# One more constant product behind each score tile, ahead of the first weighted sum of two attentions

## The chip, the cores and the metric

The kernel runs on one core of one Trainium2 chip. The metric is the device time of one execution in microseconds. Three timed runs and one profiled execution of the kernel before are given. The engines are TensorE (PE in the rows), VectorE (DVE), ScalarE (ACT), GpSimd (POOL) and SyncE (SP); each works through its own list of instructions in the order of that list and meets the others at semaphores. "Granted clock" is the share of TensorE's full clock that the chip allowed in a stretch: 1.00 is 2.4 GHz, 0.50 is 1.2 GHz.

## The reference, cut to what matters

Two layers. Each normalises x, computes an attention s and a feed-forward gate g, and adds s times silu(g). Two causal softmax attentions are in it: the narrow one (16 heads of 16, inside layer 0's feed-forward block, which then goes on to a mixture of experts) and the wide one (16 heads of 32, layer 1).

```python
# layer 0, inside the block that makes the gate: T = 2048 rows in 2 batches, 16 heads of 16
scores = jnp.einsum('bqhd,bkhd->bhqk', q, k) / math.sqrt(hd)
scores = jnp.where(causal, scores, jnp.asarray(-1000000000.0, scores.dtype))
probs = jax.nn.softmax(scores, axis=-1)
attn = jnp.einsum('bhqk,bkhd->bqhd', probs, v).reshape(Bb, Tt, d) @ Wproj
...
# layer 1: 16 heads, real and imaginary halves of 16 each
scores = (jnp.einsum('bhnd,bhmd->bhnm', q_r, k_r) + jnp.einsum('bhnd,bhmd->bhnm', q_i, k_i)) / jnp.sqrt(jnp.float32(hd))
scores = jnp.where(causal[None, None], scores, -jnp.inf)
probs = jax.nn.softmax(scores, axis=-1)
out_r = jnp.einsum('bhnm,bhmd->bhnd', probs, v_r)
...
x = x + s * g
```

## The kernel before, in words

The program runs one stage after the other: a first projection (to about 256 us), the narrow attention (`narrow_attention`, 260 to 1048 us), routing and experts and a second projection (to about 1755 us), the wide attention (`wide_attention`, to the end, with the output projection as its tail).

Both attentions treat 8 groups of 4 heads, and in each group 4 units of 512 queries. Unit 0 needs 512 keys, unit 1 1024, and so on; the first group takes its units in the order 0, 1, 2, 3. For a unit the work is:

- Score tiles (`score_tile`; S in the order tables): 128 queries of one head against up to 512 keys, into one of three banks `s`. VectorE takes the row maximum of each (`part`), and frees the bank (`item_free`). On the diagonal block of keys the narrow attention adds the mask on TensorE by two products of 64 rows (line 376), while the wide one adds it on VectorE (line 831). Tiles below the diagonal are 512 columns wide and go to line 369 or 895 without a mask.
- When all tiles of a unit have been scored, VectorE makes the shift from the maxima; TensorE transposes it (T, lines 419 and 933); VectorE copies it to `strip`, and SyncE's DMAs write it as two more rows under the queries.
- Key tiles (`key_tile`; P): the scores again, keys on the partitions, with the shift inside the product, into a bank `st`. ScalarE takes the exponential into `probs`. In the narrow attention one key tile holds two heads (lines 388 and 396), in the wide one a single head (lines 903 and 907).
- Weighted sums (V): four products of values by `probs` into the accumulator `acc` (lines 448 and 959). The first one of a unit begins with `start`, which overwrites what is in the bank. The wide attention also sums `probs` (line 972, with GpSimd's additions at line 779).

In the narrow attention the four heads of a group lie two and two on partitions 0 to 63 and 64 to 127 (`narrow_rows`): a score tile uses 48 rows and its mask 64 rows of one half, alternately by head; the wide attention has one head on 96 rows (98 with the shift).

The order is written out by hand: NARROW_ORDER and WIDE_ORDER are strings of S, P, V (and M in the wide one, for the sums), from which the schedule makes one list of events, and each engine walks the same list. TensorE thus does exactly what the string says. Up to the first V the narrow string holds 51 S, of which one is the transpose of unit 0's shift, and 6 P; the wide one 49 S with one such transpose, and 11 P. TensorE may run three score tiles ahead of VectorE (`S_SLOTS`), and two (narrow) or three (wide) key tiles ahead of ScalarE.

`quads` counts the weighted sums that TensorE has issued. `C["ident16"]` and `C["mask_qk"]` are constants of 128 x 128 bf16, made in the first stage.

Of the kernel before, what the change touches and what calls it, by code (L numbers as in the profile page):

```python
# [13 lines left out]
P = 128  # L14
# [150 lines left out]
def narrow_attention(nc, tag, C, q_hi, q_lo, k_hi, k_lo, v, out, q_first, k_first, first_ld, masks, A, heads, kv_sum, kvd, X):  # L165
# [17 lines left out]
    with Ctx(nc, tag, reuse=True) as c:  # L183
# [13 lines left out]
        acc_ps = c.ps("acc", [P, QB])  # L197
# [91 lines left out]
        @block.scalar  # L289
        def _(act):  # L290
            n, evicted = 0, 0

            def evict(unit):
                act.wait_ge(pv_done, quads_done[unit])
                if evicted >= 2:
                    act.wait_ge(stored[evicted % 2], evicted // 2 * 16)
                act.activation(otile[:, evicted % 2, :], acc_ps[:, :], ACT.Copy).then_inc(out_ready, 1)

            for ev in body:
                if ev[0] == "EV":  # L300
                    evict(ev[1])
                    evicted += 1
                if ev[0] != "ST":
                    continue
                _, (g, u), kc, p = ev
                off = max(0, kc - 4 * u) * P
                quad = n // st_parts
                if quad >= RING and p == 0:
                    act.wait_ge(pv_done, quad - RING + 1)
                act.wait_ge(st_ready, n + 1)  # L310
                act.activation(probs[:, quad % RING, heads_down * p:heads_down * (p + 1), off:QB],  # L311
                               st_ps[n % st_slots][:, :, off:QB],
                               ACT.Exp, scale=EXP_SCALE).then_inc(exp_done, 1)
                n += 1
# [44 lines left out]
        @block.tensor  # L359
        def _(pe):  # L360
            def score_tile(ev, n):
                _, (g, u), qt, h, j, width = ev
                q0 = u * QB + qt * P
                diagonal = j == u
                place = s_ps[n % S_SLOTS]
                if n >= S_SLOTS:
                    pe.wait_ge(item_free, n - S_SLOTS + 1)
                rows = slice(base(h), base(h) + K)
                mm = pe.matmul(place[:, 0:width], QT[g % 2][rows, h // heads_down, q0:q0 + P],  # L369
                               KT[g % 2][rows, h // heads_down, j * QB:j * QB + width],  # L370
                               start=True, stop=not diagonal)
                if diagonal:
                    rows = slice(base(h), base(h) + 64)
                    for half in range(2):
                        wide = slice(64 * (1 - half), 64 * (1 - half) + P)
                        mm = pe.matmul(place[:, width - P:width], ident_wide[rows, wide],
                                       mask_wide[rows, wide], start=False, stop=half == 1)
                mm.then_inc(item_ready, 1)

            def key_tile(ev, n):  # L380
                _, (g, u), kc, p = ev
                off = max(0, kc - 4 * u) * P
                diagonal = kc >= 4 * u
                place = st_ps[n % st_slots]
                heads = range(heads_down * p, heads_down * (p + 1))
                for y, h in enumerate(heads):
                    rows = slice(base(h), base(h) + K + 2)
                    mm = pe.matmul(place[:, y, off:QB], KT[g % 2][rows, h // heads_down, kc * P:(kc + 1) * P],  # L388
                                   QT[g % 2][rows, h // heads_down, u * QB + off:(u + 1) * QB],
                                   start=True, stop=not diagonal)  # L390
                if diagonal:
                    for half in range(2):
                        for y, h in enumerate(heads):
                            rows = slice(base(h), base(h) + 64)
                            wide = slice(64 * (1 - half), 64 * (1 - half) + P)
                            mm = pe.matmul(place[:, y, off:off + P], ident_wide[rows, wide],  # L396
                                           back_wide[rows, wide], start=False, stop=half == 1)
                mm.then_inc(st_ready, 1)

            pe.wait_ge(C["const_ready"], C["const_count"])  # L400
            pe.wait_ge(masks.ready, 6)
            n = pairs = quads = 0
            loaded, valued = {0}, set()
            pe.wait_ge(first_ld, FIRST_LOADS)
            for ev in body:
                g = ev[1][0]
                if ev[0] == "S":
                    if g not in loaded:
                        loaded.add(g)
                        pe.wait_ge(qk_ld[g % 2], QK_LOADS * (g // 2 + g % 2))  # L410
                    score_tile(ev, n)
                    n += 1
                elif ev[0] == "T":
                    t = place_of[ev[1]]
                    pe.wait_ge(item_free, n - S_SLOTS + 1)
                    pe.wait_ge(shift_ready, t + 1)
                    rows = s_ps[n % S_SLOTS][0:2 * HG, 0:QB // 2].bitcast(F16)
                    for qt in range(4):
                        mm = pe.transpose(rows[:, qt * P:(qt + 1) * P],
                                          shift[:, t % 2, qt * HG:(qt + 1) * HG, :]  # L420
                                          .rearrange("p h two -> p (h two)"),
                                          C["ident_f16"][:, :])
                    mm.then_inc(item_ready, 1)
                    n += 1
                elif ev[0] == "ST":
                    _, (g, u), kc, p = ev
                    if kc == 0 and p == 0:
                        if g == 1:
                            pe.wait_ge(const_ld, HG * 16)
                        pe.wait_ge(row_ready[place_of[ev[1]] % 2], 16 * HG * (place_of[ev[1]] // 2 + 1))  # L430
                    if pairs >= st_slots:
                        pe.wait_ge(exp_done, pairs - st_slots + 1)
                    key_tile(ev, pairs)
                    pairs += 1
                elif ev[0] == "PV":
                    _, (g, u), kc = ev
                    off = max(0, kc - 4 * u) * P
                    last = kc == 4 * u + 3
                    if kc == 0 and place_of[ev[1]]:
                        pe.wait_ge(out_ready, place_of[ev[1]])  # L440
                    if ev[1] == units[0]:
                        pe.wait_ge(first_v, 16)
                    elif g not in valued:
                        valued.add(g)
                        pe.wait_ge(v_ld[g % 2], 16 * (g // 2 + 1))
                    pe.wait_ge(exp_done, st_parts * (quads + 1))
                    for h in range(HG):
                        mm = pe.matmul(acc_ps[32 * h:32 * h + 32, off:QB],  # L448
                                       V[g % 2][:, kc, 32 * h:32 * h + 32], probs[:, quads % RING, h, off:QB],
                                       start=kc == 0, stop=last)  # L450
                    mm.then_inc(pv_done, 1)
                    quads += 1
# [182 lines left out]
def wide_attention(nc, tag, C, q_hi, q_lo, k_hi, k_lo, v, out, W, carried, turned, share, x_all, g_all, result):  # L635
# [21 lines left out]
    with Ctx(nc, tag) as c:  # L657
# [13 lines left out]
        acc_ps = c.ps("acc", [P, QB])  # L671
# [216 lines left out]
        def _(pe):  # L888
            def score_tile(ev, n):
                _, (g, u), qt, h, j, width = ev  # L890
                q0 = u * QB + qt * P
                place = s_ps[n % S_SLOTS]
                if n >= S_SLOTS:
                    pe.wait_ge(item_free, n - S_SLOTS + 1)
                pe.matmul(place[:, 0:width], QT[g % 2][0:K, h, q0:q0 + P],  # L895
                          KT[g % 2][0:K, h, j * QB:j * QB + width], start=True, stop=True).then_inc(item_ready, 1)
# [21 lines left out]
            for ev in body:  # L918
# [3 lines left out]
                if ev[0] == "S":  # L922
# [2 lines left out]
                        pe.wait_ge(qk_ld[g % 2], QK_LOADS * loads(g))  # L925
                    score_tile(ev, n)
                    n += 1
                elif ev[0] == "T":
                    t = place_of[ev[1]]
                    pe.wait_ge(item_free, max(n - S_SLOTS + 1, shifted[ev[1]]))  # L930
# [18 lines left out]
                elif ev[0] == "PV":  # L949
# [8 lines left out]
                    for h in range(HG):  # L958
                        mm = pe.matmul(acc_ps[32 * h:32 * h + 32, off:QB],  # L959
                                       V[g % 2][:, kc, 32 * h:32 * h + 32], probs[:, slots.slot[quads], h, off:QB],  # L960
                                       start=kc == 0, stop=kc == 4 * u + 3)
                    mm.then_inc(pv_done, 1)
                    quads += 1
                elif ev[0] == "SM":
# [6 lines left out]
                    for h in range(HG):  # L971
                        mm = pe.matmul(sum_ps[32 * h:32 * h + 32, off:QB], C["ones32"][:, :],  # L972
                                       probs[:, slots.slot[slots.first[totals]], h, off:QB],
                                       start=kc == 0, stop=kc == steps_of(u) - (slots.last[totals] - slots.first[totals]) - 1)
# [3 lines left out]
            for s, k, half in OUTPUTS:  # L978
# [4 lines left out]
                for y in range(2):  # L983
                    t = 2 * half + y
                    for g in range(4):
                        mm = pe.matmul(place[:, y * D:(y + 1) * D], carried.a[k][:, g, t * P:(t + 1) * P], carried.w[:, g, :],  # L986
                                       start=g == 0, stop=g == 3)
# [2065 lines left out]
```

## Time and profile before

| | us |
|---|---|
| three timed runs | 2771.80, 2784.95, 2997.43 |
| their median | 2784.95 |
| the profiled execution | 2774.08 |
| its span, first to last instruction | 2772.3 |
| narrow attention, first score tile to first weighted sum | 260.21 to 286.24 |
| wide attention, first score tile to first weighted sum | 1757.76 to 1784.03 |

Times in the rows are us from the span's start, durations of one instruction are ns where a column says so. A matmul's duration holds a fixed latency that the next one overlaps, so the distance between starts, not the duration, tells the pace. In the view by windows each stretch has its length, then busy us (and number of instructions begun) of the engines, then the granted clock of TensorE.

### The profile page before, as it was taken

The page shows a single profiled execution, that of the slowest core. Times are in us where ns is not written, and L with a number is a line of the kernel's source. Part 1 is how long each engine was busy: PE and PEld are TensorE (multiplying, and loading weights), DVE is VectorE, ACT ScalarE, POOL GpSimd, SP SyncE. Part 2 cuts the span into 40 slices and gives each one's busy share as a digit, 9 for nine tenths or more (in the row PEclk, how much of TensorE's full clock was granted, in tenths as well). Part 3 has the DMA queues.
Part 4 walks back from the last instruction along what each step waited for, and adds up shares of the span by engine and source line. Part 5 has one row for each costly group of instructions (what it writes and reads, how often), then busy time and mean ns, then how long its engine had stood idle before and what let it go on. Part 6 is the DMA issues. An engine that isn't in the chain of part 4 may idle for free. (4 is left out here: it accounts for less than half of the span.)

```text
span 2772.3 us, 48909 instructions
## 1 busy us (share of the span) xinstructions
PE 2598.7 (94%) x19041; PEld 1236.6 (45%) x19041; DVE 2259.9 (82%) x4726; ACT 1598.1 (58%) x2599; POOL 998.8 (36%) x542
## 2 busy tenths in 40 slices
PE   7998999999999997699999798899999999999999
PEld 4665333333333335466666554333333333333337
DVE  7987999999999977688886687698888888878753
ACT  3543467777777785444443465356666666666660
POOL 1000001101110110321200430168888878889890
PEclk9998799999999998799999999899999999999999
DMA  4242212320332124332220478312020320302203
GB/s 141 68 107 81 50 19 54 71 55 21 67 71 47 29 60 123 76 99 90 96 79 27 138 216 227 91 40 70 9 70 13 73 70 9 70 18 68 77 9 129
DMA packets 143719, 203.06 MB, mean 73 GB/s; under 512 B 14480, under 2 KB 110176, under 8 KB 140528
## 3 DMA queue, kind: packets, MB, share of 16 engines
q1 hardware_dynamic: 133072, 175.34, 23.3%
q0 software_dynamic: 9056, 24.59, 4.1%
q8 instruction: 150, 2.46, 0.4%
q14 instruction: 81, 0.66, 0.1%
q10 hardware_dynamic: 1360, 0.01, 0.0%
HBM read 123.34 MB, written 76.02 MB: 72 GB/s over the span
## 5 line engine op out<-in xcount | busy, mean ns | idle before, releaser
L779 POOL TENSOR_TENSOR at_probs<-at_probs 128x2048 f32<-128x2048 f32 (+3 forms) x205 | 726.5, 3549 | 153.6 <-PE at_acc L959 137.4
L816 ACT ACTIVATE at_probs<-at_st 128x512 f32<-128x512 f32 (+3 forms) x1280 | 588.0, 540 | 335.6 <-PE at_st L903 180.3
L330 DVE TENSOR_REDUCE at_part<-at_s 128x1 f32<-128x512 f32 (+3 forms) x1280 | 688.3, 601 | 48.1 <-PE at_s L369 20.4
L311 ACT ACTIVATE at_probs<-at_st 128x1024 f32<-128x1024 f32 (+3 forms) x640 | 542.1, 898 | 239.8 <-PE at_st L396 137.9
L837 DVE TENSOR_REDUCE at_part<-at_s 128x1 f32<-128x512 f32 x768 | 501.4, 683 | 83.2 <-PE at_s L895 79.9
L831 DVE CUSTOM_DVE_ANT_0 at_s<-at_s,at_later 128x384 f32<-128x384 f32 (+3 forms) x512 | 247.8, 497 | 74.4 <-PE at_s L895 67.5
L448 PE MATMUL at_acc<-at_probs,at_v 128*32 128x512 f32 (+3 forms) x2560 | 304.7, 553 | 0.1
L895 PE MATMUL at_s<-all_k,all_q 96*128 96x512 f16 (+3 forms) x640 | 209.2, 362 | 9.4 <-PEq L43 4.8
L903 PE MATMUL at_st<-all_q,all_k 98*128 98x512 f16 (+3 forms) x640 | 204.2, 352 | 4.4 <-DMA all_q<-at_strip 4.1
L903 PE MATMUL at_st<-at_qT,at_kT 98*128 98x512 f16 (+3 forms) x640 | 201.7, 351 | 4.3 <-DMA at_qT<-at_strip 4.3
L369 PE MATMUL at_s<-lin_k_first,lin_q_first 48*128 48x512 f16 (+3 forms) x640 | 189.4, 376 | 15.5 <-DVE at_part L330 7.9
L895 PE MATMUL at_s<-at_kT,at_qT 96*128 96x512 f16 (+3 forms) x640 | 203.7, 349 | 0.0
L2463 PE MATMUL ex_bank<-lin_w,ex_hT 128*128 128x256 f16 x1536 | 177.9, 279 | 19.5 <-issue 19.4
L1730 POOL DMA_DIRECT2D att_sums<-att x28 | 14.5, 525 | 494.7 <-DMA att<-at_otile 494.7
L369 PE MATMUL at_s<-at_kT,at_qT 48*128 48x512 f16 (+3 forms) x640 | 173.2, 355 | 9.4 <-DVE at_part L330 7.5
L2450 PE MATMUL ex_bank<-ex_xT,lin_w 128*128 128x512 f16 x768 | 172.9, 385 | 9.1 <-issue 5.7
L2336 ACT ACTIVATE ex_h<-ex_bank,ex_b,lin_back 128x512 f32<-128x512 f32 x128 | 98.8, 777 | 139.1 <-PE ex_bank L2450 129.0
L2463 PEld LDWEIGHTS ex_bank<-lin_w,ex_hT 128*128 128x128 f16 x1536 | 153.0, 100 | 44.9 <-issue 22.8
L388 PE MATMUL at_st<-lin_q_first,lin_k_first 50*128 50x512 f16 (+3 forms) x640 | 146.6, 362 | 5.3 <-ACT at_probs L311 2.8
L388 PE MATMUL at_st<-at_qT,at_kT 50*128 50x512 f16 (+3 forms) x640 | 132.1, 349 | 6.2 <-ACT at_probs L311 2.7
L959 PE MATMUL at_acc<-at_probs,all_v 128*32 128x512 f32 (+3 forms) x1280 | 136.4, 535 | 0.0
L959 PE MATMUL at_acc<-at_probs,at_v 128*32 128x512 f32 (+3 forms) x1280 | 133.7, 534 | 0.0
(378 smaller groups left out, 3923.5 us busy)
## 6 DMA issues: line engine op xcount, KB each, us to landing
att<-at_otile SPq DMA_DIRECT2D x64, 256.0 KB, 2.1
lin_w_raw<-in_W SPq DMA_DIRECT2D x16, 1024.0 KB
at_v<-v SPq DMA_DIRECT2D x11, 1024.0 KB, 11.0
v<-pr_vt SPq DMA_DIRECT2D x32, 256.0 KB
exp_out<-ex_ot SPq DMA_DIRECT2D x32, 256.0 KB
v<-p_vt SPq DMA_DIRECT2D x32, 256.0 KB
p_xs<-in_x SPq DMA_DIRECT2D x8, 512.0 KB
qhi<-p_parts SPq DMA_DIRECT2D x8, 512.0 KB
```

Of the source, the lines that this page charges most:

```text
L311: act.activation(probs[:, quad % RING, heads_down * p:heads_down * (p + 1), off:QB], st_ps[n % st_slots][:, :, off:QB], ACT.Exp, scale=EXP ...
L330: dve.tensor_reduce(part[:, w % 2, qt * HG + h, j:j + 1], s_ps[n % S_SLOTS][:, 0:width], AX.X, ALU.max).then_inc(item_free, 1)
L369: mm = pe.matmul(place[:, 0:width], QT[g % 2][rows, h // heads_down, q0:q0 + P], KT[g % 2][rows, h // heads_down, j * QB:j * QB + width], ...
L388: mm = pe.matmul(place[:, y, off:QB], KT[g % 2][rows, h // heads_down, kc * P:(kc + 1) * P], QT[g % 2][rows, h // heads_down, u * QB + off ...
L448: mm = pe.matmul(acc_ps[32 * h:32 * h + 32, off:QB], V[g % 2][:, kc, 32 * h:32 * h + 32], probs[:, quads % RING, h, off:QB], start=kc == 0 ...
L779: pool.tensor_tensor(total, total, probs[:, slots.slot[quad], :, off:QB], ALU.add).then_inc(add_done, 1)
L816: act.activation(probs[:, slots.slot[quad], h, off:QB], st_ps[n % ST_SLOTS][:, off:QB], ACT.Exp, scale=EXP_SCALE).then_inc(exp_done, 1)
L837: dve.tensor_reduce(part[:, w % 2, qt * HG + h, j:j + 1], s_ps[n % S_SLOTS][:, 0:width], AX.X, ALU.max).then_inc(signal(i), 1)
L895: pe.matmul(place[:, 0:width], QT[g % 2][0:K, h, q0:q0 + P], KT[g % 2][0:K, h, j * QB:j * QB + width], start=True, stop=True).then_inc(ite ...
L903: mm = pe.matmul(place[:, off:QB], KT[g % 2][0:K + 2, h, kc * P:(kc + 1) * P], QT[g % 2][0:K + 2, h, u * QB + off:(u + 1) * QB], start=Tru ...
L959: mm = pe.matmul(acc_ps[32 * h:32 * h + 32, off:QB], V[g % 2][:, kc, 32 * h:32 * h + 32], probs[:, slots.slot[quads], h, off:QB], start=kc ...
L2463: mm = pe.matmul(d[:, t * D:(t + 1) * D], hT[cb][:, of_h, n, (2 * m + t) * P:(2 * m + t + 1) * P], w2[:, of_w, n, :], start=n == of_w == o ...
```

## The change

In both attentions, as long as no weighted sum has been issued, each score tile is followed on TensorE by one product of the two constants: 128 rows, 128 columns of weights (`ident16`), and `mask_qk` read twice as 256 moving columns, into the first 256 columns of the accumulator's bank. It waits for nothing and signals nothing.

```diff
@@ narrow_attention, TensorE's list @@
                     score_tile(ev, n)
                     n += 1
+                    if quads == 0:
+                        pe.matmul(acc_ps[:, 0:2 * P].rearrange("p (a b) -> p a b", a=2), C["ident16"][:, :],
+                                  C["mask_qk"][:, :].unsqueeze(1).to_broadcast([P, 2, P]), start=True, stop=True)
                 elif ev[0] == "T":
@@ wide_attention, TensorE's list @@
                     score_tile(ev, n)
                     n += 1
+                    if quads == 0:
+                        pe.matmul(acc_ps[:, 0:2 * P].rearrange("p (a b) -> p a b", a=2), C["ident16"][:, :],
+                                  C["mask_qk"][:, :].unsqueeze(1).to_broadcast([P, 2, P]), start=True, stop=True)
                 elif ev[0] == "T":
```

In the changed program the lines behind the first insertion stand 3 lower, those behind the second 6 lower.

TensorE's list at the first score tiles of the narrow attention (`s0` to `s2` are the three banks of score tiles, `acc` the accumulator), as a piece of the difference:

```order
 L369 MATMUL at0_s0<-lin_k_first,lin_q_first 128x128
 L376 MATMUL at0_s0<-lin_mask_wide,lin_ident_wide 128x128 x2
+L414 MATMUL at0_acc<-all_mask_qk,all_ident16 128x256
 L369 MATMUL at0_s1<-lin_k_first,lin_q_first 128x128
 L376 MATMUL at0_s1<-lin_mask_wide,lin_ident_wide 128x128 x2
+L414 MATMUL at0_acc<-all_mask_qk,all_ident16 128x256
```

Two score tiles of different heads, which followed each other directly, now have a 128-row product between them.

TensorE's list at the first key tiles of the narrow attention (`st0` and `st1` are their banks), before:

```order
L388 MATMUL at0_st0<-lin_q_first,lin_k_first 128x512 x2
L396 MATMUL at0_st0<-lin_back_wide,lin_ident_wide 128x128 x4
L369 MATMUL at0_s0<-lin_k_first,lin_q_first 128x512
L369 MATMUL at0_s1<-lin_k_first,lin_q_first 128x256
L376 MATMUL at0_s1<-lin_mask_wide,lin_ident_wide 128x128 x2
L388 MATMUL at0_st1<-lin_q_first,lin_k_first 128x512 x2
```

and the same stretch of the changed program:

```order
L388 MATMUL at0_st0<-lin_q_first,lin_k_first 128x512 x2
L396 MATMUL at0_st0<-lin_back_wide,lin_ident_wide 128x128 x4
L369 MATMUL at0_s0<-lin_k_first,lin_q_first 128x512
L414 MATMUL at0_acc<-all_mask_qk,all_ident16 128x256
L369 MATMUL at0_s1<-lin_k_first,lin_q_first 128x256
L376 MATMUL at0_s1<-lin_mask_wide,lin_ident_wide 128x128 x2
L414 MATMUL at0_acc<-all_mask_qk,all_ident16 128x256
L388 MATMUL at0_st1<-lin_q_first,lin_k_first 128x512 x2
```

A key tile's own products keep their places; the added product stands between a score tile and the key tile that follows it.

TensorE's list at the first score tiles of the wide attention, in the changed program; before, the rows of the score tiles stood there alone:

```order
L898 MATMUL at1_s0<-all_k,all_q 128x128
L932 MATMUL at1_acc<-all_mask_qk,all_ident16 128x256
L898 MATMUL at1_s1<-all_k,all_q 128x128
L932 MATMUL at1_acc<-all_mask_qk,all_ident16 128x256
L898 MATMUL at1_s2<-all_k,all_q 128x128
```

Nothing moved against another instruction; one row came in behind each score tile.

## Rows read from the trace of the kernel before

**Rows 1.** The page: busy us (share of the span) and instructions of each engine.

```profile
PE 2598.7 (94%) x19041; PEld 1236.6 (45%) x19041; DVE 2259.9 (82%) x4726; ACT 1598.1 (58%) x2599; POOL 998.8 (36%) x542
```

**Rows 2.** Windows: the bodies of the narrow and of the wide attention.

```profile
core 0: us, PE busy (x) PEld busy (x) DVE busy (x) ACT busy (x) POOL busy (x), PEclk, DMA share, GB/s
400.00:1048.00 648.00, 625.66 (x6296) 235.27 (x6292) 604.16 (x1169) 485.24 (x592) 80.65 (x120) 0.99 0.26 53
1860.00:2400.00 540.00, 537.56 (x3844) 196.01 (x3836) 460.26 (x1189) 352.47 (x758) 446.82 (x138) 1.00 0.20 49
```

**Rows 3.** Windows: the narrow attention's opening and what follows it.

```profile
256.00:260.20 4.20, 0.00 (x0) 0.02 (x1) 0.00 (x0) 0.00 (x0) 0.00 (x0) 0.86 0.63 207
260.20:268.00 7.80, 7.72 (x51) 3.88 (x52) 7.01 (x17) 0.00 (x0) 0.00 (x0) 0.50 0.16 39
268.00:274.40 6.40, 4.80 (x27) 2.17 (x27) 5.60 (x15) 0.00 (x0) 0.00 (x0) 0.50 0.02 5
274.40:286.20 11.80, 11.80 (x78) 6.37 (x77) 11.62 (x22) 4.67 (x6) 0.00 (x0) 0.50 0.22 67
286.20:289.80 3.60, 3.60 (x24) 1.08 (x23) 2.84 (x8) 0.28 (x2) 0.00 (x0) 0.50 0.00 0
289.80:296.60 6.80, 5.05 (x44) 1.87 (x43) 5.96 (x14) 2.90 (x5) 0.00 (x0) 1.00 0.46 77
296.60:313.60 17.00, 16.65 (x85) 4.82 (x85) 13.29 (x25) 6.12 (x7) 1.77 (x4) 0.50 0.82 158
```

**Rows 4.** Windows: the wide attention's opening.

```profile
1754.00:1757.70 3.70, 0.00 (x0) 0.00 (x0) 0.50 (x1) 1.18 (x2) 0.13 (x1) 0.97 0.60 160
1757.70:1766.90 9.20, 6.95 (x19) 1.84 (x19) 8.02 (x36) 1.16 (x1) 0.69 (x2) 0.50 0.02 5
1766.90:1774.00 7.10, 6.92 (x20) 1.85 (x20) 6.95 (x23) 0.00 (x0) 0.00 (x0) 0.50 0.01 2
1774.00:1781.40 7.40, 7.33 (x25) 3.09 (x24) 6.35 (x18) 3.14 (x6) 0.00 (x0) 0.50 0.00 0
1781.40:1784.00 2.60, 2.50 (x15) 0.98 (x13) 2.25 (x6) 1.98 (x6) 0.00 (x0) 1.00 0.00 0
```

**Rows 5.** Timeline of TensorE in the wide opening: start us, us.

```profile
1757.76 0.48 PE L895 MATMUL at_s<-all_k,all_q 96*128 96x128 f16 x3 [4.84 <-PEq L43]
...
1784.03 1.06 PE L959 MATMUL at_acc<-at_probs,all_v 128*32 128x512 f32 x8
```

**Rows 6.** Groups by form on TensorE, 260 to 286.2 us: line, names, shapes, count | busy, mean ns.

```profile
L369 PE MATMUL at_s<-lin_k_first,lin_q_first 48*128 48x512 f16 x26 | 13.7, 606 | 0.1
L376 PE MATMUL at_s<-lin_mask_wide,lin_ident_wide 64*128 64x128 bf16 x64 | 12.4, 310 | 0.0
...
L369 PE MATMUL at_s<-lin_k_first,lin_q_first 48*128 48x128 f16 x8 | 2.0, 285 | 5.9 <-PEq L43 4.8 <-DVE at_part L330 1.0
```

**Rows 7.** Timeline of TensorE in the narrow opening: start us, us.

```profile
260.21 0.30 PE L369 MATMUL at_s<-lin_k_first,lin_q_first 48*128 48x128 f16 x2 [4.82 <-PEq L43]
...
284.51 0.61 PE L369 MATMUL at_s<-lin_k_first,lin_q_first 48*128 48x512 f16 x1
284.52 0.42 PE L388 MATMUL at_st<-lin_q_first,lin_k_first 50*128 50x256 f16 x1
...
286.24 1.93 PE L448 MATMUL at_acc<-at_probs,at_v 128*32 128x512 f32 x8
```

**Rows 8.** Timeline of VectorE in the narrow opening: start us, us, count.

```profile
260.72 0.68 DVE L330 TENSOR_REDUCE at_part<-at_s 128x1 f32<-128x128 f32 x3 [4.86 <-PE at_s L376]
261.61 6.28 DVE L330 TENSOR_REDUCE at_part<-at_s 128x1 f32<-128x128 f32 x13 [0.20 <-PE at_s L376]
...
272.94 13.30 DVE L330 TENSOR_REDUCE at_part<-at_s 128x1 f32<-128x512 f32 x24 [0.30 <-PE at_s L369]
```

## The prediction

> **What bounds the kernel now.** I read the page first, then stages by windows, then the two openings that the change touches by windows, by groups and in order of time. The page has TensorE busy 94% of the span and VectorE 82% [rows 1]. In the body of the narrow attention TensorE is busy 625.66 of 648 us and VectorE 604.16; in that of the wide one TensorE has 537.56 of 540 [rows 2]. TensorE works through a list whose order is fixed, so what comes late to it in an opening arrives late at the end, unless a later gap takes it up; in these bodies there is little gap.
>
> The openings are another matter. In the narrow one (260.2 us, first score tile, to 286.2, first weighted sum) the granted clock is 0.50, that is 1.2 GHz, in every stretch [rows 3]. It fell while TensorE did nothing for 4.2 us ahead of the first tile, and stayed down for some 30 us in which TensorE's own row says 7.72 of 7.80 and 11.80 of 11.80 us busy. It rose only behind the first weighted sum, fell again after 289.8 to 296.6, where TensorE was busy 5.05 of 6.8 us, and stayed at 0.50 for 17 us more. In the wide opening it fell in the same kind of gap, stayed at 0.50 through score tiles and most of the first key tiles, and was back at 1.00 from 1781.4, before the first weighted sum at 1784.03 [rows 4, 5].
>
> Who ends last there? VectorE: busy 7.01 of 7.8, 5.60 of 6.4 and 11.62 of 11.8 us in the narrow opening [rows 3], 8.02 of 9.2, 6.95 of 7.1, 6.35 of 7.4 in the wide one [rows 4]. TensorE at half clock still keeps up with VectorE's maxima, with almost nothing to spare. So a faster clock alone has little to give in an opening, and more work at the slow clock has much to take.
>
> **What the change adds.** Nothing is removed and no wait is added. Behind each of the 50 score tiles ahead of the narrow attention's first weighted sum, and of the 48 ahead of the wide one's, stands one product of 128 rows x 128 columns with 256 columns moving. It writes columns of the accumulator's bank, which nobody reads before the first weighted sum overwrites it with start. No semaphore, DMA, or other engine's instruction moves.
>
> **Price of one product.** No such product is in the opening of before, so I take the step between widths. At 0.50 a 48-row tile of 512 columns shows 606 ns and one of 128 columns 285 ns [rows 6]: (606 - 285)/3 = 107 ns for 128 columns, the rest being fixed latency that the next product overlaps. Call 107 ns a block; at full clock it is half. A product of the change is two blocks: 0.21 us slow, 0.11 us fast. From both sides: 98 x 0.21 = 21 us if all stand on the path at the slow clock, nothing if all lie in waits for VectorE.
>
> **Narrow, clock down.** Score tiles use 48 or 64 rows, of one half of the array or the other, by head. The timeline shows what that gives now: a tile at 284.51 and a key product at 284.52 start together and run side by side [rows 7]. A 128-row product behind each tile needs both halves, so score tiles no longer run beside one another or beside key tiles, and TensorE's work goes in single file. The Trainium skill's page "TensorE: Matmul & The Clock Gate", section "Part 3: Packing small matmuls — row/col tiling", has it as a rule that small products in distinct row groups of the array run concurrently; rows 7 agree, and by that rule the change loses the concurrency, as I count here. If a 128-row product did not part its neighbours, the sum would be that of rival D.
>
> Unit 0, 16 tiles: widths 1 to 4 blocks, four of each, are 40 blocks; two masks each, 32; added products, 32: 104 blocks = 11.1 us. VectorE does these 16 in 7.2 us (260.72 to 267.89, three and thirteen rows [rows 8]). So TensorE now ends last, by some 3.9 us. From there to the first weighted sum are 34 tiles: 18 of 512 columns without masks (72 blocks), 16 with (40 + 32), 68 blocks of added products, 4 for the transposes, and six key tiles whose two heads do run side by side (6, 5 and 4 blocks, twice each: 30): 246 blocks = 26.3 us. Together 37.4 us at 1.2 GHz against the 26.0 us between 260.21 and 286.24 [rows 7]: **+11.4 us** if the clock stays down until the first weighted sum.
>
> **Narrow, clock up.** At 2.4 GHz the 350 blocks are 18.7 us and VectorE is the limit again. It was idle for 0.8 + 0.8 + 0.2 us of the three stretches [rows 3], 0.5 of it before the first tile came: the best is **-1.3 us**.
>
> Between these ends I have to choose when the clock rises. While only score tiles run it does not, I think: TensorE still does mostly half-height products there, now one after another, and the stretch at 296.6 to 313.6, where half-height tiles mix with 128-row sums, stayed at 0.50 for 17 us at 16.65 busy [rows 3]. Where key tiles fill both halves at once and the added products stand between, it may rise. From the first key tile on are 21 score tiles: 168 blocks = 17.9 us slow; VectorE does its row of 24 tiles in 13.30 us [rows 8], so 21 in 11.6. Rising at the first key tile saves 6.3, halfway some 3.2. I take halfway: +11.4 - 3.2 = **+8.2 us**, with -1.3 and +11.4 as the ends.
>
> **Wide.** Score tiles are 96 rows and carry no masks on TensorE, so they never ran side by side. Unit 0 is 40 + 32 = 72 blocks, 7.7 us slow, against 8.02 us busy of VectorE in that stretch [rows 4]: hidden, or 0.3 late at the first small tiles. TensorE then does nearly only wide work, so I expect the clock up from about 1771, not 1781.4. What that gives back is VectorE's idle time, 0.15 + 1.05 + 0.35 us in the three stretches to 1784.0 [rows 4], of which I take two thirds: -1.0 + 0.3 = **-0.7 us**. Ends: -1.5; and, with the clock down throughout, unit 1's 217 blocks (64 + 40 tiles, 64 added, 4 transposes, 45 key tiles) are 23.2 us from 1766.9, which is 1790.1 against 1784.0: +6.1.
>
> **Sum.** The profiled execution took 2774.08 us, 2772.3 of it span and 1.8 around. 2774.1 + 8.2 - 0.7 = 2781.6, say **2782**. The three timed runs were 2771.80, 2784.95 and 2997.43, median 2784.95, so the profiled one lies near the fast end and 11 us below that median; I keep its scale and let the range take in the spread. Behind the first weighted sum the same instructions follow, but the 17 us at 0.50 may come elsewhere, longer or not at all. At full clock that stretch would be VectorE's 13.29 us [rows 3], so one such stretch more or less is 3.7 us either way.
>
> **Rivals.**
> B, the clock comes up early in both openings. For it: TensorE gets one full-height product per tile from the first on, and the wide opening shows a rise with nothing but 96- to 128-row products ahead of it [rows 4]. Against: the narrow row, 11.80 of 11.80 busy, still at 0.50. Price: -1.3 - 1.5, and half of 3.7 off the later stretch: -4.6, 2769.5, say 2770. The Trainium skill, "TensorE: Matmul & The Clock Gate", "Part 1: The HAM clock gate", says the default is throttled and activity releases it; by that rule B is the outcome. The trace agrees only partly: a busy row of half-height products released nothing.
> C, the slow end: the clock stays down to the first weighted sum in both attentions. The added products then sit on TensorE's path all the way; it decides from the point where TensorE's single file is longer than VectorE's row, and in unit 1 of the wide attention that is so from the start: 23.2 us of blocks against 6.95 + 6.35 + 2.25 = 15.6 us of VectorE [rows 4]. +11.4 + 6.1, and one further slow stretch 3.7: 2795. For it: the 17 us at 0.50 with weighted sums in them; against: the wide rise at 1781.4.
> D, it does nothing: neighbours still run side by side and the added products fall into waits for VectorE. For it: TensorE was busy only 4.80 of 6.4 us at 268 to 274 [rows 3] and 6.95 of 9.2 in the wide opening [rows 4]; against: 11.80 of 11.80 after 274.4. It gives 2774.
>
> **Chances.** Forecast (narrow late, wide early) 0.50, B 0.22, D 0.15, C 0.13. The forecast's own range is +5.1 - 1.5 to +11.4 + 0.3, 2778 to 2786. For 8 in 10 I reach to B less a few us and to C: 2766 to 2796, which also holds the two near runs. About 2%, 56 us, is what a measurement of this kernel can tell from no change; every case lies within 22 us, so within 2% has 0.97, slower 0.02, faster 0.01.
>
> **What would show it.** Right: 50 rows of the added product in the narrow opening, most near 0.41 us; score tiles and key products no longer starting together; unit 0's row of maxima stretched from 7.2 to about 11 us with VectorE waiting for the masks' line; the first weighted sum some 34 us after the first tile, not 26; in the wide opening a clock of 1.00 by about 1771 and the first weighted sum up to 1.5 us earlier. Wrong: a clock of 1.00 within unit 0 of the narrow attention (then B), VectorE as busy as before with the clock down (then D), or 0.50 up to the wide opening's first weighted sum (then C).

## The result

The changed kernel took 2799.65 us (median of 10 runs, 2788.36 to 2809.63) against 2778.66 for the kernel before, measured again beside it (10 runs). The ratio is 1.0081, 95% interval 1.0062 to 1.0100: about 22 us slower. One run of the kernel before, 2997.43 us, fell in a slow state and is left out of the ratio. The prediction was 2782, range 2766 to 2796: the sign was right, the size was not, and the range was missed.

The profiled execution has a span of 2794.6 us, 22.3 longer than before. The page's row of engines:

```profile
PE 2622.9 (94%) x19139; PEld 1246.2 (45%) x19139; DVE 2263.4 (81%) x4726; ACT 1598.7 (57%) x2599; POOL 997.2 (36%) x542
```

98 more matmuls and as many weight loads than in [rows 1], and 24 us more of TensorE; the other engines do what they did. The narrow opening by windows (length, busy us of PE, PEld, DVE, ACT and POOL with counts, clock, DMA share, GB/s):

```profile
257.10:261.30 4.20, 0.00 (x0) 0.00 (x0) 0.00 (x0) 0.00 (x0) 0.00 (x0) 1.00 0.63 210
261.30:275.90 14.60, 14.57 (x64) 5.93 (x64) 7.27 (x16) 0.00 (x0) 0.00 (x0) 0.50 0.09 22
275.90:310.10 34.20, 34.20 (x145) 12.01 (x147) 21.69 (x42) 4.87 (x6) 0.00 (x0) 0.50 0.07 24
310.10:340.10 30.00, 29.60 (x164) 9.41 (x163) 22.69 (x43) 10.25 (x12) 1.78 (x4) 0.50 0.58 106
340.10:374.00 33.90, 31.38 (x264) 10.41 (x262) 33.55 (x64) 22.09 (x26) 0.00 (x0) 1.00 0.03 9
```

Unit 0's sixteen maxima now lie in a stretch of 14.6 us in which VectorE is busy for 7.27; before, VectorE had 7.01 of 7.8 [rows 3]. The clock is 0.50 through the whole opening and for 30 us behind it. TensorE's list in order of time, first tiles and last ones before the first weighted sum:

```profile
261.33 0.26 PE L369 MATMUL at_s<-lin_k_first,lin_q_first 48*128 48x128 f16 x1 [4.81 <-PEq L43]
...
262.07 0.28 PE L369 MATMUL at_s<-lin_k_first,lin_q_first 48*128 48x128 f16 x1
262.15 0.42 PE L376 MATMUL at_s<-lin_mask_wide,lin_ident_wide 64*128 64x128 bf16 x2
262.50 0.40 PE L414 MATMUL at_acc<-all_mask_qk,all_ident 128*128 128x256 bf16 x1
262.83 0.29 PE L369 MATMUL at_s<-lin_k_first,lin_q_first 48*128 48x128 f16 x1
...
310.06 1.93 PE L451 MATMUL at_acc<-at_probs,at_v 128*32 128x512 f32 x8
```

The first weighted sum came 48.7 us after the first tile, before 26.0 [rows 7]. The rhythm is read from the starts. Tile to next tile is 262.83 - 262.07 = 0.76 us, where five blocks of 107 ns (one of the tile, two masks, two of the added product) make 0.53. From the tile to the added product are 0.43 us with three blocks (0.32) of work; from the added product to the next tile 0.33 with two blocks (0.21). So 0.11 us stand ahead of the added product, and 0.11 more behind it. The weight loads, in the same view for PEld, show where:

```profile
262.08 0.22 PEld L376 LDWEIGHTS at_s<-lin_mask_wide,lin_ident_wide 64*128 64x128 bf16 x2
262.49 0.10 PEld L414 LDWEIGHTS at_acc<-all_mask_qk,all_ident 128*128 128x128 bf16 x1 [0.20 <-issue]
262.82 0.10 PEld L369 LDWEIGHTS at_s<-lin_k_first,lin_q_first 48*128 48x128 f16 x1 [0.22 <-issue]
```

The masks' loads start while the tile streams; the added product's load starts only when the masks are through, and the next tile's only when the added product is. The added product itself starts at 262.50, 0.01 us behind the start of its load, so by these records the 0.11 us lies ahead of both.

In the wide opening the clock went as follows:

```profile
1780.90:1787.30 6.40, 6.15 (x28) 3.67 (x29) 5.32 (x25) 1.11 (x1) 0.64 (x2) 0.52 0.02 5
1787.30:1790.70 3.40, 2.07 (x11) 0.67 (x10) 3.22 (x12) 0.00 (x0) 0.00 (x0) 0.97 0.00 0
1790.70:1793.80 3.10, 3.10 (x15) 1.35 (x14) 2.86 (x11) 0.00 (x0) 0.00 (x0) 0.50 0.00 0
1793.80:1806.30 12.50, 12.17 (x76) 5.33 (x75) 12.50 (x35) 5.04 (x11) 0.00 (x0) 0.99 0.01 3
```

It is up 6.4 us after the first tile, down again for 3.1 us, and up for good 13 us after the first tile, before 24 us after it [rows 4, 5]; VectorE then has no idle time left (12.50 of 12.50). The first weighted sum comes 25.4 us after the first tile, before 26.3: a gain of 0.9. Here the added products cost no gap:

```profile
1784.27 0.53 PE L898 MATMUL at_s<-all_k,all_q 96*128 96x384 f16 x1
1784.59 0.42 PE L932 MATMUL at_acc<-all_mask_qk,all_ident 128*128 128x256 bf16 x1
1784.80 0.53 PE L898 MATMUL at_s<-all_k,all_q 96*128 96x384 f16 x1
```

From tile to tile 0.53 us, which is five blocks and nothing else.

Where the 22.3 us of span come from, by the starts of these instructions: the first tile 1.1 later than before (the stage ahead, which is unchanged), the narrow opening +22.7, from the first weighted sum to the last of the narrow attention -3.5, between the attentions +2.8 (unchanged work again), the wide opening -0.9, the rest 0.

### The profile page after: what moved, and what is told of

Read it like the earlier page. It is cut to its first block and busy times, and to the rows that moved or that the text cites. A ratio compares the mean times of both kernels' runs of the same rounds, so it can differ in the third digit from the quotient of the medians.

```text
span 2794.6 us, 49105 instructions
## 1 busy us (share of the span) xinstructions
PE 2622.9 (94%) x19139; PEld 1246.2 (45%) x19139; DVE 2263.4 (81%) x4726; ACT 1598.7 (57%) x2599; POOL 997.2 (36%) x542
## 5 line engine op out<-in xcount | busy, mean ns | idle before, releaser
L369 PE MATMUL at_s<-lin_k_first,lin_q_first 48*128 48x512 f16 (+3 forms) x640 | 195.1, 381 | 14.2 <-DVE at_part L330 7.1
```

## The experiments

Two theories were set against each other. L: a product that uses all 128 rows, between products that use 48 or 64, has a price of its own at each change of height (the number of rows in use), some 0.11 us, which L reads as a weight load that no longer hides. C: the price is the columns and the lost side-by-side work, as predicted, and the rest comes from the clock. Further rivals stand in the expectations.

**The two halves apart.** First the narrow insertion alone (the wide one taken out), then the wide one alone.

```diff
 # wide_attention
-                    if quads == 0:
-                        pe.matmul(acc_ps[:, 0:2 * P].rearrange("p (a b) -> p a b", a=2), C["ident16"][:, :],
-                                  C["mask_qk"][:, :].unsqueeze(1).to_broadcast([P, 2, P]), start=True, stop=True)
```

> The added products in the narrow attention alone. Theory L (a full-height product between half-height ones has its own weights' load exposed, and exposes that of the next tile, 0.11 us each at the slow clock, on top of its 0.21 us of columns): the opening, first tile to first weighted sum, is 48.8 us as with the whole change, against 26.0 before, and the whole time is 21 to 23 us over before. Rival T (part of the 21 us comes from the wide attention or from what stands between the two): clearly less, 11 to 15 us.

Measured: ratio 1.0086, interval 1.0062 to 1.0111; the opening 48.7 us. The whole loss is in the narrow attention.

```diff
 # narrow_attention
-                    if quads == 0:
-                        pe.matmul(acc_ps[:, 0:2 * P].rearrange("p (a b) -> p a b", a=2), C["ident16"][:, :],
-                                  C["mask_qk"][:, :].unsqueeze(1).to_broadcast([P, 2, P]), start=True, stop=True)
```

> The added products in the wide attention alone. Theory L: there is nothing to expose in the wide opening, so first tile to first weighted sum is 25.4 us as with the whole change, against 26.3 before, and the whole time is 0.9 us under before, within what can be measured. Rival T: 5 to 10 us over before.

Measured: ratio 0.9989, interval 0.9976 to 1.0002; the wide opening 25.4 us. The wide part saves one to two microseconds in its opening: the three profiled executions with the added products there show 25.4 us each, the seven without them (the kernel before and six of the runs here) 26.3 to 27.2. In the whole time that can't be told from nothing.

**Fewer columns.** The same 50 products, 32 columns in place of 256.

```diff
 # narrow_attention, wide one taken out
-                        pe.matmul(acc_ps[:, 0:2 * P].rearrange("p (a b) -> p a b", a=2), C["ident16"][:, :],
-                                  C["mask_qk"][:, :].unsqueeze(1).to_broadcast([P, 2, P]), start=True, stop=True)
+                        pe.matmul(acc_ps[:, 0:32], C["ident16"][:, :], C["mask_qk"][:, 0:32], start=True, stop=True)
```

> Narrow attention alone, the same 50 full-height products with 32 moving columns in place of 256. Theory L: the columns shrink from 100 blocks to 12, the two exposed loads per product stay (100 blocks of 0.107 us): 250 + 12 + 100 = 362 blocks, an opening of about 39 us, 12 to 13 us over before in the whole. Rival C (the price is the columns and the single file, and the rest is the clock's doing): 262 blocks or VectorE's pace, an opening of about 28 us, 0 to 3 us over before.

Measured: ratio 1.0049, interval 1.0034 to 1.0064, 13.6 us; the opening 39.4 us, where L said 39 and C 28. An eighth of the columns leaves more than half of the loss:

```profile
260.82 0.28 PE L369 MATMUL at_s<-lin_k_first,lin_q_first 48*128 48x128 f16 x1
260.90 0.42 PE L376 MATMUL at_s<-lin_mask_wide,lin_ident_wide 64*128 64x128 bf16 x2
261.25 0.21 PE L414 MATMUL at_acc<-all_mask_qk,all_ident 128*128 128x32 bf16 x1
261.39 0.29 PE L369 MATMUL at_s<-lin_k_first,lin_q_first 48*128 48x128 f16 x1
```

From tile to added product 0.43 us, as in the changed kernel; from there to the next tile 0.14, of which 0.03 are columns. The two 0.11 stayed.

**The same columns, half the changes of height.** 25 products of 512 columns, behind every second tile.

```diff
 # narrow_attention, wide one taken out
-                    if quads == 0:
-                        pe.matmul(acc_ps[:, 0:2 * P].rearrange("p (a b) -> p a b", a=2), C["ident16"][:, :],
-                                  C["mask_qk"][:, :].unsqueeze(1).to_broadcast([P, 2, P]), start=True, stop=True)
+                    if quads == 0 and ev[3] % 2 == 1:
+                        pe.matmul(acc_ps[:, :].rearrange("p (a b) -> p a b", a=4), C["ident16"][:, :],
+                                  C["mask_qk"][:, :].unsqueeze(1).to_broadcast([P, 4, P]), start=True, stop=True)
```

> Narrow attention alone, 25 full-height products of 512 columns, one behind every second score tile: the same columns, half the changes between heights, and the two heads of a pair may run side by side. Theory L: 242 blocks of work and 50 of exposed loads, an opening of about 31 us, 5 us over before. Rival C: 242 blocks, 26 us, no change. If neither the loads nor the pairs matter but only the columns: 37 us, 11 us over before.

Measured: the opening 34.0 us, with the clock at 0.50 up to its end; ratio 1.0011, interval 0.9993 to 1.0028, so the 5 us over before that L gave for the whole time are neither shown nor excluded. The opening is 14.7 us shorter than with the change's 50 products for the same columns. L's 31 was short by 3, probably because TensorE and VectorE wait for each other more than the count of blocks allows for (VectorE busy 25.85 of the 34.0 us); which waits make up the 3 us was not worked out. This run lowers the changes of height and brings back work side by side at once. By L's count 50 changes of height fewer are 5.4 us of the 14.7 and the rest is the single file; that split is an estimate, as no run moves one without the other.

**The same places, half the height.** As the run just shown, but the product uses rows 64 to 127 only, the half on which the tile ahead of it ran.

```diff
 # narrow_attention, against the kernel before; nothing added in the wide one
+                    if quads == 0 and ev[3] % 2 == 1:
+                        pe.matmul(acc_ps[:, :].rearrange("p (a b) -> p a b", a=4), C["ident16"][64:P, :],
+                                  C["mask_qk"][64:P, :].unsqueeze(1).to_broadcast([64, 4, P]), start=True, stop=True)
```

> Narrow attention alone, 25 products of 512 columns behind every second score tile as in the run with full-height products there, but of 64 rows, those of the tile's own half. Theory L (the change of height exposes the loads and parts the halves): the loads hide as the masks' do, the other half runs on, and the opening is 26 to 27 us against 34.0 with 128 rows; the whole time 0 to 2 us over before. Rival H (a product of constants there costs this much whatever its height): an opening near 34 us, 7 us over before.

Measured: the opening 27.9 us, against 34.0 with 128 rows; ratio 1.0013, interval 1.0003 to 1.0024, 3.6 us over before. TensorE in order of time:

```profile
259.96 0.63 PE L414 MATMUL at_acc<-all_mask_qk,all_ident 64*128 64x512 bf16 x1
260.03 0.41 PE L376 MATMUL at_s<-lin_mask_wide,lin_ident_wide 64*128 64x128 bf16 x2
...
266.53 0.60 PE L369 MATMUL at_s<-lin_k_first,lin_q_first 48*128 48x512 f16 x1
266.56 0.63 PE L414 MATMUL at_acc<-all_mask_qk,all_ident 64*128 64x512 bf16 x1
267.13 0.61 PE L369 MATMUL at_s<-lin_k_first,lin_q_first 48*128 48x512 f16 x1
```

The next head's tile at 266.53 runs beside the added product at 266.56. L's 26 to 27 was 1 us short, and the whole time 2 us over its 0 to 2; H is out. The clock has a hand in this run, as it was up for 6.9 us of the opening:

```profile
279.00:285.90 6.90, 6.21 (x51) 2.71 (x49) 6.81 (x14) 2.22 (x3) 0.00 (x0) 0.99 0.00 0
```

But the run further down that has the same narrow products, with the change's own ones in the wide attention, stayed at 0.50 through this opening, and it took 28.6 us, so the clock is not what parts 27.9 from 34.0:

```profile
259.90:288.50 28.60, 27.37 (x179) 15.13 (x179) 25.52 (x56) 4.86 (x6) 0.00 (x0) 0.50 0.13 39
```

A product of constants at that place costs little if it has the height of its neighbours.

**The clock brought up.** Two full-height products of 512 columns behind every second tile, twice the columns of the run with one.

```diff
 # narrow_attention, against the kernel before; nothing added in the wide one
+                    if quads == 0 and ev[3] % 2 == 1:
+                        for y in range(2):
+                            pe.matmul(acc_ps[:, :].rearrange("p (a b) -> p a b", a=4), C["ident16"][:, :],
+                                      C["mask_qk"][:, :].unsqueeze(1).to_broadcast([P, 4, P]), start=True, stop=True)
```

> Narrow attention alone, two full-height products of 512 columns behind every second score tile, twice the columns of the run with one. If the clock stays at 0.50: 242 + 100 + 50 = 392 blocks of 0.107 us, an opening of 42 us, 16 us over before. If the clock comes up early in the opening (the prediction's rival B): the blocks are half as long, VectorE is the limit, the opening is 26 to 29 us, and the whole time 0 to 3 us over before and not under it, since VectorE was idle for 1.3 us only.

Measured: the opening 30.2 us, 3.8 less than with half as many columns; ratio 1.0004, interval 0.9991 to 1.0016. The windows of this run:

```profile
260.40:266.90 6.50, 6.42 (x38) 1.95 (x38) 2.49 (x8) 0.00 (x0) 0.00 (x0) 0.50 0.19 47
266.90:290.60 23.70, 22.84 (x170) 8.74 (x166) 22.03 (x46) 4.86 (x6) 0.00 (x0) 1.00 0.11 35
290.60:301.20 10.60, 8.34 (x70) 3.03 (x69) 9.73 (x22) 3.62 (x5) 0.00 (x0) 0.99 0.39 61
301.20:318.20 17.00, 16.75 (x89) 5.07 (x90) 13.19 (x24) 6.11 (x7) 1.77 (x4) 0.50 0.76 149
```

Here the clock is up 6.5 us after the first tile, and stays up to the first weighted sum and beyond. The first stretch holds most of the loss (eight maxima, 2.49 us, in 6.5), and from then on VectorE is the limit, 22.03 of 23.7. This is as near to the prediction's rival B as these runs come, though in the narrow attention alone and with four times the columns behind every second tile, and it gains nothing: what a fast clock gives back in an opening is bounded by VectorE. The same run shows the price of a change of height at 2.4 GHz:

```profile
268.83 0.28 PE L376 MATMUL at_s<-lin_mask_wide,lin_ident_wide 64*128 64x128 bf16 x4
269.04 0.60 PE L415 MATMUL at_acc<-all_mask_qk,all_ident 128*128 128x512 bf16 x2
269.58 0.39 PE L369 MATMUL at_s<-lin_k_first,lin_q_first 48*128 48x512 f16 x1
```

From the pair of products to the next tile are 0.54 us; eight blocks at full clock are 0.43. Ahead of a pair of products it is alike: from two tiles of 512 columns side by side at 276.27 to the products at 276.59 are 0.32 us, and four blocks are 0.21. Again 0.11: it doesn't halve with the clock.

**Half height in the narrow attention and the change's own products in the wide one.** The 64-row edit above, with the wide insertion kept.

> The 64-row products in the narrow attention and the change's own products in the wide one. Theory L: the narrow opening as in the 64-row run alone, the wide one 25.4 us, together 1 to 4 us under before, at the edge of what can be measured; at least 20 us under the whole change.

Measured: ratio 1.0004, interval 0.9996 to 1.0013; openings 28.6 and 25.4 us. By the two ratios it is 21 us better than the change, as L said, but not better than the kernel before: the 2.5 us lost in the narrow opening eat the 0.9 gained in the wide one. That expectation was a miss. No version tried beats the kernel before by more than its interval; the nearest is the wide part alone.

**A shorter load.** The change's 50 products with 32 columns of weights.

```diff
 # narrow_attention, wide one taken out
-                        pe.matmul(acc_ps[:, 0:2 * P].rearrange("p (a b) -> p a b", a=2), C["ident16"][:, :],
+                        pe.matmul(acc_ps[0:32, 0:2 * P].rearrange("p (a b) -> p a b", a=2), C["ident16"][:, 0:32],
```

> Narrow attention alone, the change's 50 full-height products of 256 columns, but with 32 columns of weights in place of 128 (their result goes to 32 partitions of the accumulator). If what is exposed is the length of the weights' load (128 columns, 0.107 us), the product's own load shrinks by 0.08 us and the next tile's stays: an opening of 48.7 - 50 x 0.08 = 44.7 us. If it is a fixed price for changing the height of the rows in use, whatever the weights: 48.7 us, 22 us over before.

Measured: the opening 48.0 us, ratio 1.0085, interval 1.0069 to 1.0102. So the 0.11 us is nearly fixed and doesn't follow the count of weights. The load's own record, in the view by line, hardly shrank either:

```profile
L414 PEld LDWEIGHTS at_acc<-all_mask_qk,all_ident x50: 98/99/100, 259.8 to 307.4; 128*32 128x32 bf16 x50
```

In the changed kernel the same view has:

```profile
L414 PEld LDWEIGHTS at_acc<-all_mask_qk,all_ident x50: 105/105/105, 261.7 to 309.7; 128*128 128x128 bf16 x50
```

99 ns against 105 (the three numbers are the shortest, the median and the longest). So this run doesn't part a load that no longer hides from a fixed price. The records lean to a wait that stands ahead of the load (262.49 and 262.50 above), but what the engine does in the 0.11 us stays open; that it is paid at each change of height, and not between the products of the wide attention, the runs show.

Two more places show that it isn't the height alone. In the changed kernel an added product also stands ahead of the transposes (line 422 there), which use 128 rows like it, but 8 columns of weights:

```profile
278.95 0.40 PE L414 MATMUL at_acc<-all_mask_qk,all_ident 128*128 128x256 bf16 x1
279.28 0.59 PE L422 MATMUL at_s<-all_ident_f,at_shift 128*8 128x128 f16 x4
```

From start to start are 0.33 us for two blocks (0.21): the 0.11 again, without a change of height. With 32 columns of weights in the added product it is gone:

```profile
276.85 0.39 PE L414 MATMUL at_acc<-all_mask_qk,all_ident 128*32 128x256 bf16 x1
277.04 0.63 PE L422 MATMUL at_s<-all_ident_f,at_shift 128*8 128x128 f16 x4
```

That is 0.19 us. Ahead of the first weighted sum (128 rows, 32 columns of weights) it is the same: 0.33 us in the changed kernel, 0.01 in this run, where the two start together. So the price goes with a change of the part of the array in use, from 64 rows to 128 or from 128 columns of weights to 8 or 32; in the narrow opening all but two of the 100 changes are changes of height.

## Why the prediction was wrong, point by point

- **What ends last in the opening**: VectorE before, TensorE at the slow clock after. Right: VectorE's idle time is what grew, 7.3 of 14.6 us in unit 0's stretch.
- **Price of one product, "two blocks: 0.21 us slow, 0.11 us fast"**: this step failed. It counted columns and left out what stands at either end. In the narrow attention a product costs four blocks at the slow clock, 0.21 + 2 x 0.11 = 0.43 us; the term left out is 50 x 0.22 = 11 us. The step between two widths of one shape, from which the price was taken, can't show it, since in such a row the next load is hidden. What stands beside the columns was called "fixed latency that the next product overlaps"; between products of one height it is overlapped, at a change of height 0.11 us is not. The run with 32 columns shows it most directly, the one with 64 rows from the other side. The trace of before shows the price already, where the last score tile (four blocks, 0.43 us) stands ahead of the first weighted sum of 128 rows at 286.24 [rows 7]; from start to start are 0.54 us:

```profile
285.70 0.60 PE L369 MATMUL at_s<-lin_k_first,lin_q_first 48*128 48x512 f16 x1
```

- **Narrow, clock down, +11.4 us**: the count of 350 blocks in single file was right as far as it went: 37.4 us, and 100 changes of height at 0.11 make 48.4, measured 48.7. The rule of the Trainium skill, "TensorE: Matmul & The Clock Gate", "Part 3: Packing small matmuls — row/col tiling", on which the loss of side-by-side work leant, is borne out: tile and added product run together when they lie in different halves of 64 rows (266.53 and 266.56 above), and in the changed kernel no score tile starts beside an added product of 128 rows.
- **When the clock rises, "I take halfway"**: wrong. It stayed at 0.50 through the opening and 30 us more. The 3.2 us taken off never came. The reason given for doubt, the 17 us at 0.50 with full-height sums mixed in, was the better guide. Why the clock stayed down these runs don't show. TensorE's row reads 34.20 of 34.20 busy all the while, though two gaps of 0.11 us stand in the 0.76 us of each short tile; and in the run with 64-row products the clock did rise for 6.9 us, with no product of more than 64 rows ahead of it in the opening but the four transposes.
- **Wide, -0.7 us**: measured -0.9, with the clock up 6.4 us after the first tile, down once for 3.1 us and up for good 13 us after it, where one rise was foreseen, at that time. 96-row tiles and 128-row products follow each other with no gap.
- **Sum**: 8.2 - 0.7 was forecast for what measured 22.7 - 0.9. The miss in the two openings is +11.3 (the ends of the product), +3.2 (the clock) and -0.2 (wide). The rest of the way from 2782 to 2799.65 is mostly the scale: the sum starts from the profiled execution, 2774.08, and the kernel before measured 2778.66.
- **Rivals**: C was nearest with its time, 2795, by luck: it was right that the clock stays down in the narrow attention, but its +11.4 there is half of the 22.7 measured, and its +6.1 in the wide attention, where -0.9 was measured, made up for much of that. B did not happen here; its price, -4.6, was not tested as such, but the run in which the clock came up after 6.5 us gained nothing (ratio 1.0004). D is out: score tiles no longer ran beside their neighbours.
- **Range**: its upper end was C's time with no room for a price not seen in the trace. The bound "98 x 0.21 = 21 us" was called an upper end while resting on the same step.

## What to carry to other kernels

A product that is put in to keep TensorE busy has to fit its neighbours: take its rows from the half that they use, or put it where the shape changes anyway (the second was not tried here). Before counting an inserted instruction by its columns, look in the trace for the distance between starts at a place where such a change of shape already stands; a step between widths of one shape hides the ends. And when another engine sets the pace of a stretch, a faster clock there is worth that engine's idle time and no more.

## What the hardware showed that was not expected

- A change between 48- or 64-row and 128-row products cost 0.11 us each way, at 1.2 GHz and at 2.4 GHz alike, with 128 or with 32 columns of weights; between 96-, 98- and 128-row products it cost nothing that the starts show. The same 0.11 us stood between 128-row products where the columns of weights went from 128 to 8 or 32, and was gone where both had 32 or fewer.
- Adding work made an opening shorter: with 25 products of 512 columns it took 34.0 us, with 50 at the same 25 places 30.2, since the clock came up 6.5 us after the first tile and not only at the first weighted sum.
- TensorE's row can read fully busy (34.20 of 34.20 us) while the clock stays at 1.2 GHz: through 48.7 us of opening and 30 us behind it.
